# Graph attention over 8192 nodes: value chunks 288 bytes apart instead of 260

## What was changed

The last axis of `val1` and `val2` grows from 130 to 144 numbers of float16, so that chunk c begins 288c bytes into its buffer in place of 260c. The last 14 numbers of a chunk are neither written nor read. The two matmuls take the first 130. Each buffer grows by 64 x 28 = 1792 bytes a partition, so what is allocated behind the two moves by 3584 bytes. The writers of the values address them by `val[:, part[i], 0:W]` and `val[:, part[i], W:2 * W]` as before.

```diff
+VAL_PITCH = 144
@@
-        val1 = sb("val1", [NC, 2 * W], F16)
-        val2 = sb("val2", [NC, 2 * W], F16)
+
+        val1 = sb("val1", [NC, VAL_PITCH], F16)
+        val2 = sb("val2", [NC, VAL_PITCH], F16)
@@ add_pair
                                 ins = pe.matmul(acc[:, bank, o:o + 2 * W], mask[:, q, k, :, c],
-                                                (val1, val2)[m][:, (v * SUB + q) * PAIR + c, :],
+                                                (val1, val2)[m][:, (v * SUB + q) * PAIR + c, 0:2 * W],
@@ add_unit
                         ins = pe.matmul(acc[:, bank, o:o + 2 * W], mask[:, k * P:(k + 1) * P, c],
-                                        (val1, val2)[m][:, u * PAIR + c, :],
+                                        (val1, val2)[m][:, u * PAIR + c, 0:2 * W],
```

## The computation

```python
def reference(x, adj, L0_gnn_a):            # x: 8192 x 64 f32, adj: 8192 x 8192 int32 of 0 and 1
    h = jnp.maximum(_layernorm(x, axis=-1), 0.0)
    # attention layer, with D = 64, ALPHA = 0.2, MASK_VAL = -9e15
    wh1 = h @ a[:D, :]
    wh2 = h @ a[D:, :]
    e = wh1 + wh2.T
    e = jnp.where(e > 0, e, ALPHA * e)
    scores = jnp.where(adj > 0, e, MASK_VAL)
    attention = jax.nn.softmax(scores, axis=1)
    return x + jax.nn.relu(attention @ h)
```

## The kernel as it stood

| | |
|---|---|
| median of 3 runs | 691.94 us (690.29 to 692.71) |
| profiled execution | 692.2 us |
| its span in the trace | 690.1 us |
| PE busy, share of the span | 610.3 us, 88% |
| ACT | 569.8 us, 83% |
| DVE | 554.4 us, 80% |
| POOL | 334.5 us, 48% |
| PE's share of the chain that ended last | 76% |

### Profiler output for the unedited kernel

One profiled execution on the slowest core, in us unless ns is written; L12 is line 12 of the kernel. 1 busy time (PEld: TensorE's weight loads), 2 busy tenths in 40 slices (PEclk: granted clock), 3 DMA queues, 4 the chain that ended last, 5 costly groups with the idle time before them and its releaser, 6 DMA issues.

```text
span 690.1 us, 23497 instructions
## 1 busy us (share of the span) xinstructions
PE 610.3 (88%) x10438; PEld 606.3 (88%) x10438; DVE 554.4 (80%) x914; ACT 569.8 (83%) x583; POOL 334.5 (48%) x368
## 2 busy tenths in 40 slices
PE   0116989999999999999999999999998999989993
PEld 0016989999999999999999999999998999989993
DVE  6798988887787977887788787888786877868885
ACT  4219979899896998799797997799799987799940
POOL 4979996369534824375135632275326432331002
PEclk9998999999999999999999999999999999999997
DMA  9999999999999999999999999999999999999910
GB/s 177 105 105 107 107 107 107 107 107 107 107 107 108 117 107 108 118 107 107 107 117 108 107 107 118 107 107 107 117 107 107 107 107 117 108 107 107 103 15 19
DMA packets 72263, 72.93 MB, mean 106 GB/s; under 512 B 4320, under 2 KB 70240, under 8 KB 72160
## 3 DMA queue, kind: packets, MB, share of 16 engines
q0 software_dynamic: 69632, 67.13, 103.4%
q1 hardware_dynamic: 2528, 4.26, 1.8%
HBM read 270.60 MB, written 2.10 MB: 395 GB/s over the span
## 4 chain that ended last, share of the span: by engine, by line
PE 76%; DVE 13%; ACT 3%; issue 2%; POOL 2%; DMA 2%; SPq 0%; DVEq 0%; ACTq 0%; POOLq 0%
PE acc L775 45%; PE acc L758 14%; PE turned L721 11%; PE turned L734 4%; ACT work L664 3%; DVE seen L968 2%; DVE work L963 2%; DVE work L964 2%; DMA a_b<-in_L_gnn_a 2%; PE turned L794 1%; POOL last L545 1%; DVE s_raw L877 1%; DVE val L930 1%; DVE big L227 1%; ACT last L687 0%
## 5 line engine op out<-in xcount | busy, mean ns | idle before, releaser
L664 ACT ACTIVATE work<-s_row,t 128x1024 int8<-128x1024 f32 x448 | 469.3, 1151 | 24.6 <-DVE work L964 24.4
L775 PE MATMUL acc<-val,work 128*128 128x130 f16 x6144 | 387.6, 220 | 0.3 <-ACT last L687 0.3
L775 PEld LDWEIGHTS acc<-val,work 128*128 128x128 fp8e5 x6144 | 363.2, 97 | 0.6 <-ACT last L687 0.4
L461 POOL DMA_DIRECT2D edges<-in_adj x256 | 185.1, 735 | 249.4 <-PE turned L721 186.0
L963 DVE TENSOR_TENSOR work<-turned,work 128x512 int32<-128x512 int32 x224 | 154.0, 687 | 63.1 <-PE turned L721 37.0
L968 DVE TENSOR_TENSOR seen<-turned,seen 128x512 int32<-128x512 int32 x256 | 175.0, 684 | 0.0
L964 DVE SCALAR_TENSOR_TENSOR work<-work,turned 128x512 int32<-128x512 int32 x224 | 151.6, 677 | 0.0
L721 PE MATMUL turned<-ident_b,edges 128*128 128x128 bf16 x1536 | 118.2, 220 | 36.1 <-DMA edges<-in_adj 19.6
L721 PEld LDWEIGHTS turned<-ident_b,edges 128*128 128x128 bf16 x1536 | 98.1, 114 | 38.2 <-issue 32.6
L758 PE MATMUL acc<-val,work 128*128 128x130 f16 x2048 | 131.3, 221 | 0.0
L758 PEld LDWEIGHTS acc<-val,work 128*128 128x128 fp8e5 x2048 | 123.5, 98 | 0.0
(11 more groups left out here) (115 smaller groups left out, 240.2 us busy)
## 6 DMA issues: line engine op xcount, KB each, us to landing
edges<-in_adj POOLq DMA_DIRECT2D x256, 256.0 KB, 42.8
x_all<-in_x SPq DMA_DIRECT2D x4, 512.0 KB, 6.7
out<-last SPq DMA_DIRECT2D x7, 256.0 KB, 6.1
out<-last SPq DMA_DIRECT2D x1, 160.0 KB, 3.0
out<-last SPq DMA_DIRECT2D x1, 96.0 KB, 2.1
a_b<-in_L_gnn_a SPq DMA_DIRECT2D x1, 64.0 KB, 13.9
```

What stands on the lines that cost most here:

```text
L461: pool.dma_start(edges[:, v, g], adj_rows[:, b, g * PAIR:(g + 1) * PAIR, v * SCOLS:(v + 1) * SCOLS]).then_inc(pair_in[v][g], 16)
L664: ins = act.activation(side[:, :, c], s_row[:, b % 2], ACT.Sign, bias=t[:, chunk:chunk + 1], scale=1.0)
L775: ins = pe.matmul(acc[:, bank, o:o + 2 * W], mask[:, k * P:(k + 1) * P, c], (val1, val2)[m][:, u * PAIR + c, :], start=u == 0 and c == 0 a ...
```

## Forecast, written ahead of the run

The prediction took TensorE to bound the kernel where the change acts, at 2.29 us a unit. Its sum was 691.9 - 0 = 691.9 us with a slight lean downward, so it forecast 691.7 us, range 689.5 to 694.0.

## Timing with the edit

Change in run time: -1.4%.

| | before | after |
|---|---|---|
| median | 692.33 us (690.29 to 693.35, 4 runs) | 682.23 us (681.95 to 684.18, 4 runs) |
| ratio | | 0.986, 95% interval 0.9837 to 0.9882 |
| profiled execution, span | 692.2 us, 690.1 us | 682.48 us, 680.3 us |

A forecast was written before the change was run, and what follows sets the result against it.

The forecast's parts named there:

- What bounds the kernel: Middle of the run: TensorE bounds it, 32 value matmuls then 8 transposes of a later unit, 2.29 us a unit.
- the cost of where a chunk begins: Value reads of 6144 + 2048 matmuls: removed cost 0 to 2.5 us at the outside (8192 x 0.3 ns), likeliest 0.
- a comparison of units: Four units in a row, all eight phases within 32 bytes: 1 ns a matmul would lengthen one by 0.03 us.
- Counting blocks of 32 bytes per read: Value reads: 260 bytes touch nine blocks of 32 bytes at every phase, and nine after the change.
- a quicker TensorE would soon meet ScalarE: Limit on any gain: two sign passes of 1151 ns on ScalarE are 2.30 us a unit.
- The way to a slower kernel: Masks, edges, signs moved 3584 bytes: colliding reads, 1% on 512 sign passes, add 6 us, about 698 us; slower by over 0.3% 0.07.

## Looking back

### Why the prediction was wrong

The forecast was no change, 691.7 us in a range of 689.5 to 694.0, and 682.23 us was measured.

**What bounds the kernel: right.** The prediction put TensorE on the chain, one unit every 2.29 us. What each matmul lost came through in the total: 192 units x 0.032 us + 64 x 0.054 us = 9.6 us, against 692.33 - 682.23 = 10.1 us measured.

**The step that failed: the cost of where a chunk begins, put at 0 and at 2.5 us at the outside.** The prediction took it from a comparison of units. Chunk c began 260c bytes in, so four units in a row passed through all eight places within 32 bytes, each took 1.84 or 1.85 us, and so the place was said to cost nothing. The comparison looked for a cost of single starts and could not see one that every unit has in equal share. It was also coarser than it said: each place is read by 16 of a unit's 32 matmuls, so 1 ns on one place lengthens a unit by 0.016 us and not 0.03, and as every unit reads one even and one odd chunk, a cost of all odd chunks would not have shown at all. The main cause, shown: with chunks 260 bytes apart, a value matmul whose operand begins higher within its 16 bytes than that of the matmul before it takes 59.2 to 59.6 ns to the next one, in place of 56.67 ns. In the first six blocks every unit alternates between a chunk and its neighbour 260 bytes on, 4 bytes higher within 16, so every unit held 16 such steps and all were alike. The matmul behind it comes after 55.85 ns, which gives back less than a third, so the mean was 57.7 ns. With 288 bytes there are no such steps, and at full clock the value matmuls run at 56.67 ns. The removed cost was 9.6 us. That absolute phases do not matter was true, and shown: with each group of eight chunks beginning at one place of its own within 32 bytes, 0 to 28, the kernel took 682.54 us and every phase ran at 56.65 to 56.68 ns. The conclusion drawn from it was false, because the cost lies between two matmuls.

**Counting blocks of 32 bytes per read: right and beside the point.** The prediction counted nine before and nine after. A read of 260 bytes does touch as many from every start at a multiple of 4 bytes, and with chunks 272 bytes apart the kernel took 682.97 us as well. At 264 bytes it took 690.21 us. What matters is 16 bytes.

The Trainium skill, page "SBUF — State Buffer", section "Specifications (TRN2)", gives 16-byte lines for SBUF, where each cross to a new line costs. The traces agree on the 16 (682.97 us at 272 bytes, 690.21 us at 264); a read of 260 bytes touches 17 such lines from each of these starts, so the count of lines alone would have foretold no change, and no run here shows that the cost comes from such lines.

**What was overlooked in the rows of before.** The profile already held a sign against this step. The 32 matmuls of a unit took 1.84 to 1.85 us in blocks 0 to 5 and 1.87 us in blocks 6 and 7. Four units read the same 8 chunks as often in both kinds of blocks, so the difference cannot be a cost of the single chunks; it lay in their order, and went when the chunks moved (1.81 us in both). Chain of waits of the kernel before (start us, us, what), a unit of block 3 and one of block 6:

```profile
295.49 1.85 PE acc L775 x32
...
567.13 1.87 PE acc L758 x32
```

**That a quicker TensorE would soon meet ScalarE, at 2.30 us a unit: wrong.** The prediction doubled the 1151 ns that one sign pass lasts, but passes overlap at their ends. The chain after shows 26 of them in 27.02 us, 1.04 us from one to the next and 2.08 us a unit. That left room below 2.29 us, and the gain fitted in: blocks 3 to 5 took 0.98 us less each, from first to last value matmul, of the 32 x 0.032 = 1.0 us that their matmuls saved. ScalarE's share of the chain rose from 3% to 15%, so the limit is nearer, but it took next to nothing of the gain.

**The way to a slower kernel, through buffers moved by 3584 bytes: did not happen.** With these moved alone and the chunks left at 260 bytes the kernel took 693.0 us, ratio 1.0015 (0.9995 to 1.0036).

**That it is the succession and not the layout** was shown without moving an address. With chunks left 260 bytes apart and only the matmuls reordered, so that those with equal starts follow each other, units took 1.81 us as in the padded kernel. The total was 688.18 us. Of the 6 us above the padded kernel, 2.7 us are shown to come from the first units of the blocks, where the new order asks for all PSUM banks at once and waits until ScalarE has copied them out (2.27 us in place of 1.76 us in three of them). The reordering also changes which matmuls into the same place of PSUM follow each other, but that is not the cause: in the kernel before the long gap lay between two matmuls into different places, and with chunks 288 bytes apart and the second set of values 8 bytes off it lay, at 59.2 ns, between two into the same place.

What goes on when TensorE reads its operand in the 3 ns of a step up is not settled by these runs. The start times show the rule, not the mechanism.

### What to carry to other kernels

Where TensorE sets the pace and short matmuls read chunks of a moving operand in turn, make their distance a multiple of 16 bytes, or order the matmuls so that reads which start higher within 16 bytes than the one before come seldom: here one in four cost next to nothing (56.7 ns), one in two cost 1.0 ns a matmul (57.7 ns) and three in four 1.7 ns (58.4 ns). To rule out a cost by comparing units, make sure the units differ in what is suspected; a cost that each has in equal share is seen only against another order, another shape or the bare pace of the engine. Take an engine's pace from start to start, not from the duration of one instruction: 1151 ns lasted, 1040 ns apart; 220 ns lasted, 56.67 ns apart.

### What the runs showed of the hardware

- A value matmul that begins higher within its 16 bytes than the one before (a step up) is followed later. Steps of 4 and of 8 bytes cost alike where steps alternate, 59.6 and 59.5 ns to the next start. Standing alone, steps of 4 gave 58.4 ns from 0, 59.1 ns from 4 and 60.0 ns from 8; why the size differs is open. Steps down by 4, 8 or 12 bytes cost nothing. A change from 0 to 16 within 32 bytes cost nothing (56.67 ns throughout).
- After a long gap TensorE catches up: gaps of 55.8 to 55.9 ns until the mean is back at 56.67 ns. So a delay of some 2.5 ns (59.2 - 56.67) vanishes if three or more undisturbed matmuls follow.
- The steady 56.67 ns for 130 columns, each matmul with a weight load of its own, is 136 cycles at the granted 2.4 GHz (clock 1.00 in the stretches from 100 to 500 us): 6 more than the columns. Transposes of 128 columns ran at 55.86 ns on average in the kernel after. The Trainium skill, page "TensorE: Matmul & The Clock Gate", section "Back-to-back issue gap", gives N / 2.4 + 2.5 ns as the gap of isolated matmuls at full clock, an estimate of 56.7 ns for 130 columns. For a stream of weight loads and matmuls the same section of the Trainium skill has some 81 ns at 128 columns. The kernel after runs such a stream, and its 56.67 ns agree with the first figure and not with the second. Held against the 56.67 ns, the 57.7 and 58.4 ns of the kernel before were 1.0 and 1.7 ns too long.
